# Rotary rotation with its halves swapped first: another order of operations on VectorE and GpSimd

## The chip, the cores and the metric

The kernel runs as one program on the eight cores of one Trainium2 chip. Two cores share a batch row of the input and compute one half of its tokens each; no core talks to another. The metric is the device time of the slowest core, in microseconds (us). PE is TensorE, DVE is VectorE, ACT is ScalarE, POOL is GpSimd, SP is SyncE.

## What is computed

A small attention layer and a stack of six layers of windowed attention and gated feed-forward run on the same normalised input; the two results are multiplied and added to the input. Nearly all of the time is in the stack. What matters here is the rotation of queries and keys in each of its six layers:

```python
q = q * cos * scale + rotate_half(q) * sin * scale      # rotate_half(x): [-x2, x1]
k = k * cos * inv + rotate_half(k) * sin * inv
out = local_attention(q, k, v)          # windows of 32, each with the window before it
...
for i in range(DEPTH):                  # DEPTH = 6
    x = attn_layer(shift_tokens(x), ...) + x
    x = ffn_layer(shift_tokens(x), ...) + x
```

## The kernel before, in words

Channels lie on the partitions, tokens along the free dimension. Each layer's windows are cut into two *parts*: an even one (8 windows less the layer's number) and an odd one (6 windows). Each part has two *items*, the two groups of 8 heads. There are 24 items, and a part of layer L+1 needs the feed-forward result of the same part of layer L.

Every engine runs its own program in order. The main loop goes through *slots*: in slot i, each engine carries out the marks that stand in row i mod 4 of its list in the table ORDER. I call these rows kinds 0 to 3. A slot works on several items at once: it projects and rotates item i+1, scores item i, and finishes item i-1. In slots of kinds 0 and 2 (even) the output projection and the residual (y) of a part come too, in slots of kinds 1 and 3 (odd) the hidden layer of the part before, whose result (z) is what the next part's projections wait for.

The rotation of an item has these steps, each once for the queries and once for the keys. ScalarE copies the projection from PSUM with a scale (`project`, L724; marks q, k). VectorE multiplies the copy by the cosines (`cosine`, L954; cq, ck), into qr or kr. GpSimd multiplies the copy by the sines (`sine`, L1229; uq, uk), into a tile in temps. VectorE swaps the halves of that product in place, across partitions (`swap`, L963, STREAM_SHUFFLE; hq, hk). GpSimd adds it to qr or kr (`join`, L1238; jq, jk). TensorE's scores wait for both joins.

Around it stand, on VectorE: the norm of queries and keys in four links (`norms`, mark n: L970, L976, then L892 and its followers, which end in a transpose into rk_row), the score product (w0, w1: L993 and L996), the transposes of the weights (t0, t1), the residual (y, from L1038) and the gate (G). On GpSimd: the outer product of the norms (W, L1248), which w0 needs, and the normalisation of the outputs (n0, n1, L1257), which the output projection on TensorE needs. On ScalarE, the roots of the norm (mark r) stand before the Gelu table (L790) in its order.

The signs of the rotation stand in the sine table: rows whose partner is swapped have opposite signs. All of these tiles are float32 in SBUF, 768 columns per item in an odd part, and 128 columns for each window in an even part.

Of the kernel before, what the change touches and what calls it, by code (L numbers as in the profile page):

```python
# [16 lines left out]
W = 32  # L17
# [48 lines left out]
         "G g0 g1 g2 X E0 q sq k sk E1 v r k+ q+ sq+ E0+ E1+",  # L66
         "ce sk v L r",
         "G g0 g1 g2 X Z E0 q sq k sk E1 v r k+ q+ sq+ E0+"),
    DVE=("T0 T1 w0 cq w1 hq y hk ck t0 t1 s s d d d d n n T0+ n n n n",
# [3 lines left out]
    POOL=("n0 uq n1 uk jq jk n0+ W",  # L73
          "uq uk jq n1 jk W n0+",
          "uq n1 uk jk jq W n0+",
          "uq uk jq jk W n1"))


# [8 lines left out]
def gated_stack_kernel(nc, x, wq0, wl0, wk0, wv0, vec0, wog0, qkv, wo, par, w1, w2,  # L87
                       rot, mask, const, flag, out):
    f32, bf16 = mybir.dt.float32, mybir.dt.bfloat16
    ALU, ACT, AX = mybir.AluOpType, mybir.ActivationFunctionType, mybir.AxisListType  # L90

    ctx = ExitStack()
    with ctx:
# [40 lines left out]
        qE, kE, uq, uk, sqq, sqk = (temps[:, n].rearrange("p (k t) -> p k t", k=GP) for n in range(6))  # L134
# [53 lines left out]
        def sems(name, n=2):  # L188
# [12 lines left out]
        a_sT, a_exp, a_pv, a_raw, a_rT, a_den, a_rec, a_on, a_acc, a_out = (  # L201
            sem(n) for n in ("a_sT", "a_exp", "a_pv", "a_raw", "a_rT", "a_den", "a_rec", "a_on", "a_acc", "a_out"))

        xa_lo, xa_hi, xf_lo, xf_hi, zf, yf = (sem(n) for n in ("xa_lo", "xa_hi", "xf_lo", "xf_hi", "zf", "yf"))
        q_mm, k_mm, v_mm, q_ev, k_ev, v_ev = (sem(n) for n in ("q_mm", "k_mm", "v_mm", "q_ev", "k_ev", "v_ev"))
        sq_ok, cos_ok, u_ok, sh_ok, r_ok = (sems(n) for n in ("sq_ok", "cos_ok", "u_ok", "sh_ok", "r_ok"))
# [29 lines left out]
        def need(eng, s, n):  # L236

            if n > 0:
                eng.wait_ge(s, n)
# [448 lines left out]
        def _(act):  # L688
# [7 lines left out]
            for g in range(4):  # L696
                r = slice(32 * g, 32 * g + 32)
# [20 lines left out]
            def project(i, t):  # L718
                part, _, _, ka, _, e = place(i)
                n, src = (e - ka) * W, (bQ, bK)[t].rearrange("p (k t) -> p k t", k=GP)  # L720
                act.wait_ge((q_mm, k_mm)[t], i + 1)
                need(act, cos_ok[t], i)
                need(act, u_ok[t], i)
                act.activation((qE, kE)[t][:, :, 0:n], src[:, :, 0:n], ACT.Identity,  # L724
                               scale=scale(part // 2, t)).then_inc((q_ev, k_ev)[t], 1)

# [106 lines left out]
            for lot in range(8):  # L833
                if lot >= 2:
                    act.wait_ge(a_pv, lot - 1)
                for c in range(4):
                    n = 4 * lot + c
# [16 lines left out]
        def _(v):  # L854
# [93 lines left out]
            def cosine(i, t):  # L948
                _, g, par, ka, _, e = place(i)
                n = (e - ka) * W  # L950
                v.wait_ge((q_ev, k_ev)[t], i + 1)
                need(v, s_mm, 2 * i - 2)
                dst = qr[par][:, :, 0:n] if t == 0 else kr[g][:, :, W * ka:W * e]
                v.tensor_tensor(dst, (qE, kE)[t][:, :, 0:n],  # L954
                                rot_sb[:, 2 * t:2 * t + 1, W * ka:W * e].broadcast_to([128, GP, n]), ALU.mult).then_inc(cos_ok[t], 1)

            SWAP = [(i + 16) % 32 for i in range(32)]

            def swap(i, t):
                _, _, _, ka, _, e = place(i)  # L960
                a = (uq, uk)[t][:, :, 0:(e - ka) * W]
                v.wait_ge(u_ok[t], i + 1)
                v.stream_shuffle(a, a, SWAP).then_inc(sh_ok[t], 1)  # L963

            def norms(i):

# [137 lines left out]
            def on(chain, n=1):  # L1104
                def take(k):
                    if (chain, k) not in chains:
# [5 lines left out]
                         cq=(cosine, 1, 0), ck=(cosine, 1, 1), hq=(swap, 1, 0), hk=(swap, 1, 1),  # L1112
                         t0=(turn, 0, 0), t1=(turn, 0, 1), n=(on(norms), 1), nn=(on(norms, 99), 0), n9=(on(norms, 99), 1),
                         s=(on(sums), 0), ss=(on(sums, 99), -1), s9=(on(sums, 99), 0))
# [4 lines left out]
            v.wait_ge(ld_rot, 16)  # L1119
            def first_item():  # L1120

                swap(0, 0)
                yield
                cosine(0, 1)
                yield
                swap(0, 1)
                yield
                yield from norms(0)

# [28 lines left out]
            def inverse_sums(g):  # L1158
# [9 lines left out]
                v.transpose(rden.rearrange("p (w c) -> p w c", c=32), bcast(rq0[:], 32)).then_inc(a_rec, 1)  # L1168
                yield

            cosine(0, 0)
            first = first_item()
            run(first, 2)
            v.wait_ge(a_vmm, 1)
            v.wait_ge(ones_v, 1)
            v.tensor_copy(V32[:, :, :, 0:DH], bank(7).rearrange("p (k h c) -> p k h c", k=KT, c=DH)).then_inc(a_v, 1)
            for g in range(H // HG):
                chain = maxima(g - 1) if g else iter(())
                for j in range(MT):
                    n = turns.index((g, j))  # L1180
# [25 lines left out]
        def _(pool):  # L1206
# [17 lines left out]
            def sine(i, t):  # L1224
                _, _, _, ka, _, e = place(i)
                n = (e - ka) * W
                pool.wait_ge((q_ev, k_ev)[t], i + 1)
                need(pool, r_ok[t], i)
                pool.tensor_tensor((uq, uk)[t][:, :, 0:n], (qE, kE)[t][:, :, 0:n],  # L1229
                                   rot_sb[:, 2 * t + 1:2 * t + 2, W * ka:W * e].broadcast_to([128, GP, n]), ALU.mult).then_inc(u_ok[t], 1)  # L1230

            def join(i, t):
                _, g, par, ka, _, e = place(i)
                n = (e - ka) * W
                pool.wait_ge(cos_ok[t], i + 1)
                pool.wait_ge(sh_ok[t], i + 1)
                r = qr[par][:, :, 0:n] if t == 0 else kr[g][:, :, W * ka:W * e]
                pool.tensor_tensor(r, r, (uq, uk)[t][:, :, 0:n], ALU.add).then_inc(r_ok[t], 1)  # L1238

            def outer(i):  # L1240

# [133 lines left out]
```

## Time and profile before

| | before |
|---|---|
| median of 3 runs | 526.92 us (524.18 to 527.16) |
| profiled execution: time, span of its slowest core | 524.9 us, 523.1 us |
| spans of the eight cores | 512.7 to 523.1 us |
| PE busy | 424.6 us (81%) |
| DVE busy | 364.9 us (70%), 870 instructions |
| ACT busy | 273.5 us (52%) |
| POOL busy | 272.3 us (52%), 183 instructions |
| sines (L1229), 48 | 95.4 us, mean 1998 ns |
| swaps (L963), 48 | 47.9 us, mean 1001 ns |

No engine is busy throughout, so the shares do not say what bounds the kernel. The loop is a chain through all four engines, and the way to read it is slot by slot: which wait ends last there. The first 94 us or so belong to the small attention layer and the start of the stack; after it come the slots, some 16 to 17 us each in the middle of the run.

### The profile page before, as it was taken

Reading aid. Unit: us, or ns where it says so; the run is one execution under the profiler, and the core shown is the slowest. Engines: PE = TensorE matmul, PEld = TensorE weight load, DVE = VectorE, ACT = ScalarE, POOL = GpSimd, SP = SyncE. Lnnn points to the kernel's source line nnn. Section 1 sums busy time; section 2 is a strip of 40 time slices with the busy share of each in tenths; the row PEclk is TensorE's granted clock in tenths of the full one; section 3 lists DMA queues with packets and bytes.
Section 4 is the critical chain, followed back from the end, with each engine's and each line's share of the span. In section 5 each row is a group of like instructions: output and inputs, shape, how many; then the busy total and the mean of one; then the engine's idle time right before and its main releaser. Section 6 shows DMA issues by size and latency. Waiting matters only on the chain.

```text
span 523.1 us, 20814 instructions; the slowest of 8 cores (512.7 to 523.1 us)
## 1 busy us (share of the span) xinstructions
PE 424.6 (81%) x8841; PEld 324.2 (62%) x8841; DVE 364.9 (70%) x870; ACT 273.5 (52%) x825; POOL 272.3 (52%) x183
## 2 busy tenths in 40 slices
PE   3736989788799898888988788878989798898874
PEld 1511335577677677676776676766768677686663
DVE  5558772957958859877869688687774877658533
ACT  3310465635665565574656656566554664546424
POOL 6342001739648738648367484664825757157410
PEclk9766599889999899998999999999987899878778
DMA  7761000111111111111111111111211121000000
GB/s 167 181 146 52 1 2 2 33 33 34 34 43 44 32 33 49 38 51 32 33 33 48 44 49 44 33 47 44 59 31 33 32 60 44 3 1 3 4 1 11
DMA packets 20087, 21.72 MB, mean 42 GB/s; under 512 B 1973, under 2 KB 18660, under 8 KB 19876
## 3 DMA queue, kind: packets, MB, share of 16 engines
q1 hardware_dynamic: 19888, 19.74, 13.8%
q8 instruction: 70, 1.15, 0.9%
q10 hardware_dynamic: 108, 0.66, 0.8%
q14 instruction: 21, 0.17, 0.1%
HBM read 18.67 MB, written 0.52 MB: 37 GB/s over the span
## 4 chain that ended last, share of the span: by engine, by line
issue 34%; POOL 21%; PE 21%; DVE 17%; DMA 4%; ACT 2%; SPq 0%; POOLq 0%; DVEq 0%; ACTq 0%
PE PS L373 20%; POOL temps L1229 8%; POOL oT L1257 4%; POOL kr L1238 4%; POOL qr L1238 3%; DVE temps L963 3%; DVE qr L954 2%; POOL weights L1248 2%; DVE kr L954 2%; DVE mx L1182 2%; DMA kst<-kst 2%; DMA kst<-oT 1%; DVE temps L993 1%; DVE xf L1038 1%; DVE xf L1040 1%
## 5 line engine op out<-in xcount | busy, mean ns | idle before, releaser
L1229 POOL TENSOR_TENSOR temps<-temps,rot_sb 128x768 f32<-128x768 f32 (+5 forms) x48 | 95.4, 1998 | 89.4 <-ACT temps L724 89.4
L747 ACT ACTIVATE temps<-temps,low 128x64 f32<-128x64 f32 x256 | 85.6, 339 | 39.2 <-DVE low L996 39.1
L373 PE MATMUL PS<-V,temps 32*32 32x64 f32 x4064 | 71.1, 221 | 18.0 <-DVE temps L1003 9.4
L373 PE MATMUL PS<-xa,slab 128*128 128x192 f32 (+5 forms) x384 | 78.8, 359 | 7.0 <-issue 3.4
L373 PEld LDWEIGHTS PS<-V,temps 32*32 32x32 f32 x4064 | 63.1, 109 | 30.3 <-issue 23.0
L724 ACT ACTIVATE temps<-PS,par_all 128x768 f32<-128x768 f32 (+5 forms) x48 | 41.9, 874 | 71.6 <-PE PS L373 67.2
L373 PEld LDWEIGHTS PS<-xa,slab 128*128 128x128 f32 x384 | 67.7, 210 | 12.6 <-issue 6.9
L1257 POOL TENSOR_TENSOR oT<-oT,rd_row 128x384 f32<-128x384 f32 (+4 forms) x48 | 50.3, 1052 | 24.4 <-DVE oT L1023 24.4
L1238 POOL TENSOR_TENSOR kr<-kr,temps 128x768 f32<-128x768 f32 (+5 forms) x24 | 41.9, 1746 | 38.5 <-DVE kr L954 31.1
L1248 POOL TENSOR_TENSOR weights<-rk_row,rn 128x768 f32<-128x768 f32 (+4 forms) x24 | 31.9, 1331 | 38.1 <-DVE rk_row L982 38.1
L954 DVE TENSOR_TENSOR qr<-temps,rot_sb 128x768 f32<-128x768 f32 (+5 forms) x24 | 32.9, 1372 | 23.2 <-ACT temps L724 23.2
L747 ACT ACTIVATION_READ_ACCUMULATOR temps<-temps,low 128x1 f32 x256 | 48.9, 191 | 0.0
L963 DVE STREAM_SHUFFLE temps<-temps 128x768 f32<-128x768 f32 (+5 forms) x48 | 47.9, 1001 | 0.0
L373 PE MATMUL PS<-oT,wo_sb 128*128 128x192 f32 (+4 forms) x192 | 37.4, 337 | 10.3 <-POOL oT L1257 10.2
L373 PE MATMUL PS<-slab,xa 128*32 128x128 f32 x1104 | 40.4, 289 | 4.2 <-ACT temps L732 4.2
L1238 POOL TENSOR_TENSOR qr<-qr,temps 128x768 f32<-128x768 f32 (+5 forms) x24 | 42.9, 1787 | 1.4 <-DVE temps L963 1.4
L373 PE MATMUL PS<-kr,qr 64*32 64x64 f32 (+1 forms) x2048 | 41.0, 226 | 2.6 <-issue 2.6
L373 PE MATMUL PS<-temps,const_sb 128*64 128x192 f32 (+5 forms) x384 | 38.6, 345 | 3.5 <-ACT temps L732 3.5
L373 PEld LDWEIGHTS PS<-kr,qr 64*32 64x32 f32 x2048 | 32.6, 111 | 10.8 <-issue 9.2
L373 PEld LDWEIGHTS PS<-oT,wo_sb 128*128 128x128 f32 x192 | 29.7, 195 | 14.5 <-POOL oT L1257 12.7
L373 PE MATMUL PS<-xc,w_sb 128*128 128x192 f32 (+9 forms) x144 | 28.5, 337 | 12.0 <-DVE hid L1078 8.9
L993 DVE TENSOR_TENSOR temps<-PS,weights 128x384 f32<-128x384 f32 (+4 forms) x48 | 24.4, 509 | 19.5 <-PE PS L373 17.0
(123 smaller groups left out, 694.2 us busy)
## 6 DMA issues: line engine op xcount, KB each, us to landing
slab<-qkv SPq DMA_DIRECT2D x40, 192.0 KB, 2.3
wo_sb<-wo SPq DMA_DIRECT2D x10, 256.0 KB, 3.0
w_sb<-w SPq DMA_DIRECT2D x6, 341.0 KB
slab<-qkv SPq DMA_DIRECT2D x1, 1536.0 KB, 11.3
rot_sb<-rot SPq DMA_DIRECT2D x1, 896.0 KB, 13.2
kst<-kst SPq DMA_DIRECT2D x2, 384.0 KB
w_sb<-w SPq DMA_DIRECT2D x6, 128.0 KB
slab<-scr_q ACTq DMA_DIRECT2D x3, 216.0 KB
```

The costliest lines, as they stand in the source:

```text
L373: return pe.matmul(o, l, r, start=start, stop=stop, **k)
L724: act.activation((qE, kE)[t][:, :, 0:n], src[:, :, 0:n], ACT.Identity, scale=scale(part // 2, t)).then_inc((q_ev, k_ev)[t], 1)
L747: n = act.activation(seg, seg, ACT.Exp, bias=low[:, par, p, w:w + 1], scale=-1.0, accum_out=psums[:, par, p, w:w + 1])
L954: v.tensor_tensor(dst, (qE, kE)[t][:, :, 0:n], rot_sb[:, 2 * t:2 * t + 1, W * ka:W * e].broadcast_to([128, GP, n]), ALU.mult).then_inc(cos ...
L963: v.stream_shuffle(a, a, SWAP).then_inc(sh_ok[t], 1)
L993: v.tensor_tensor(mine, bank(4 + p)[:, 0:64 * nq].rearrange("p (w c) -> p w c", c=64), weights[:, p, 0:nq, :], ALU.mult).then_inc(x_ok, 1)
L1038: v.tensor_tensor(xf[64:128, W * qa + 1:W * e + 1], bF[0][64:128, 0:n], xT[64:128, c:c + n], ALU.add).then_inc(yf if fix else xf_hi, 1)
L1182: v.tensor_reduce(mx0[:, g, j:j + 1], bank(4 + n % 3), AX.X, ALU.max).then_inc(a_mx, 1)
L1229: pool.tensor_tensor((uq, uk)[t][:, :, 0:n], (qE, kE)[t][:, :, 0:n], rot_sb[:, 2 * t + 1:2 * t + 2, W * ka:W * e].broadcast_to([128, GP, n ...
L1238: pool.tensor_tensor(r, r, (uq, uk)[t][:, :, 0:n], ALU.add).then_inc(r_ok[t], 1)
L1248: pool.tensor_tensor(weights[:, :, 0:nq, :], rows, rn[:, par, 0:2, qa - ka:e - ka].unsqueeze(3).broadcast_to([128, 2, nq, 2 * W]), ALU.mul ...
L1257: pool.tensor_tensor(a, a, rd_row[:, par, p, 0:nq].rearrange("p w c -> p (w c)").unsqueeze(1).broadcast_to([128, 2, W * nq]), ALU.mult).th ...
```

## The change

VectorE now swaps the halves of ScalarE's copy, into the tile in temps. GpSimd then multiplies the swapped tile by the sines in place, and joins it. As the swap now comes ahead of the signed table, the product has the opposite sign, and the join subtracts. ScalarE may overwrite its copy once the swap and the cosine have read it, where it waited for the sine and the cosine. In even slots the keys come first, and both cosines move behind y. In odd slots both swaps stand ahead of the cosine of the queries. The first item's steps are reordered in the same way, and one wait is added for the second item's keys.

```diff
-    DVE=("T0 T1 w0 cq w1 hq y hk ck t0 t1 s s d d d d n n T0+ n n n n",
-         "T1 G0 G1 G2 w0 z w1 u cq hq t0 hk n n ck t1 s s n n n n",
+    DVE=("T0 T1 w0 hk w1 hq y cq ck t0 t1 s s d d d d n n T0+ n n n n",
+         "T1 G0 G1 G2 w0 z w1 u hq hk cq t0 n n ck t1 s s n n n n",
...
-    POOL=("n0 uq n1 uk jq jk n0+ W",
+    POOL=("n0 uk n1 uq jq jk n0+ W",
           "uq uk jq n1 jk W n0+",
-          "uq n1 uk jk jq W n0+",
+          "uk n1 uq jq jk W n0+",
           "uq uk jq jk W n1"))
...
-                need(act, u_ok[t], i)
+                need(act, sh_ok[t], i)
...
+                if (i, t) == (1, 1):
+                    v.wait_ge(a_on, 4)
...
             def swap(i, t):
...
-                v.wait_ge(u_ok[t], i + 1)
-                v.stream_shuffle(a, a, SWAP).then_inc(sh_ok[t], 1)
+                n = (e - ka) * W
+                v.wait_ge((q_ev, k_ev)[t], i + 1)
+                need(v, r_ok[t], i)
+                v.stream_shuffle((uq, uk)[t][:, :, 0:n], (qE, kE)[t][:, :, 0:n], SWAP).then_inc(sh_ok[t], 1)
...
             def sine(i, t):
...
-                pool.wait_ge((q_ev, k_ev)[t], i + 1)
-                need(pool, r_ok[t], i)
-                pool.tensor_tensor((uq, uk)[t][:, :, 0:n], (qE, kE)[t][:, :, 0:n],
+                pool.wait_ge(sh_ok[t], i + 1)
+                pool.tensor_tensor((uq, uk)[t][:, :, 0:n], (uq, uk)[t][:, :, 0:n],
...
             def join(i, t):
...
-                pool.wait_ge(sh_ok[t], i + 1)
+                pool.wait_ge(u_ok[t], i + 1)
...
-                pool.tensor_tensor(r, r, (uq, uk)[t][:, :, 0:n], ALU.add).then_inc(r_ok[t], 1)
+                pool.tensor_tensor(r, r, (uq, uk)[t][:, :, 0:n], ALU.subtract).then_inc(r_ok[t], 1)
```

VectorE, in the kind-1 slot of the middle layers whose rotation starts at 264 us of the trace, from the first rotation step on. Before:

```order
L954 TENSOR_TENSOR qr<-temps,rot_sb 128x4x192
L963 STREAM_SHUFFLE temps<-temps 128x4x192
L1003 STREAM_TRANSPOSE temps<-temps 128x320
L963 STREAM_SHUFFLE temps<-temps 128x4x192
L970 STREAM_TRANSPOSE ss_t<-PS 128x192
L976 TENSOR_SCALAR root_a<-ss_t 128x4x6
L954 TENSOR_TENSOR kr<-temps,rot_sb 128x4x192
```

The same place of the changed kernel:

```order
L966 STREAM_SHUFFLE temps<-temps 128x4x192 x2
L956 TENSOR_TENSOR qr<-temps,rot_sb 128x4x192
L1006 STREAM_TRANSPOSE temps<-temps 128x320
L973 STREAM_TRANSPOSE ss_t<-PS 128x192
L979 TENSOR_SCALAR root_a<-ss_t 128x4x6
L956 TENSOR_TENSOR kr<-temps,rot_sb 128x4x192
```

Both swaps moved ahead of the cosine of the queries; the norm's first links (L970, L976) now follow the transpose t0 directly.

VectorE in the kind-2 slot behind it, from w0 to the cosine of the keys; L1038 to L1045 are y. Before:

```order
L993 TENSOR_TENSOR temps<-PS,weights 128x384
L996 TENSOR_REDUCE low<-temps 128x6
L954 TENSOR_TENSOR qr<-temps,rot_sb 128x4x192
L993 TENSOR_TENSOR temps<-PS,weights 128x384
L996 TENSOR_REDUCE low<-temps 128x6
L963 STREAM_SHUFFLE temps<-temps 128x4x192
L1038 TENSOR_TENSOR xf<-PS,xT 64x160
L1040 TENSOR_TENSOR xf<-PS,xT 64x160
L1030 TENSOR_SCALAR xf<-xf,flag_sb 64x1
L1045 TENSOR_TENSOR xT<-PS,xT 128x160
L963 STREAM_SHUFFLE temps<-temps 128x4x192
L954 TENSOR_TENSOR kr<-temps,rot_sb 128x4x192
```

The same place of the changed kernel:

```order
L996 TENSOR_TENSOR temps<-PS,weights 128x384
L999 TENSOR_REDUCE low<-temps 128x6
L966 STREAM_SHUFFLE temps<-temps 128x4x192
L996 TENSOR_TENSOR temps<-PS,weights 128x384
L999 TENSOR_REDUCE low<-temps 128x6
L966 STREAM_SHUFFLE temps<-temps 128x4x192
L1041 TENSOR_TENSOR xf<-PS,xT 64x160
L1043 TENSOR_TENSOR xf<-PS,xT 64x160
L1033 TENSOR_SCALAR xf<-xf,flag_sb 64x1
L1048 TENSOR_TENSOR xT<-PS,xT 128x160
L956 TENSOR_TENSOR qr<-temps,rot_sb 128x4x192
L956 TENSOR_TENSOR kr<-temps,rot_sb 128x4x192
```

A swap (of the keys) stands where the cosine of the queries stood, and both cosines stand behind y.

GpSimd in the same kind-2 slot, with the semaphores each instruction waits for (index 0 is the queries', 1 the keys'; q_ev and k_ev are ScalarE's copies, sh_ok the swaps, u_ok the sines, cos_ok the cosines). Before:

```order
L1229 TENSOR_TENSOR temps<-temps,rot_sb 128x4x192 [waits r_ok0,q_ev]
L1257 TENSOR_TENSOR oT<-oT,rd_row 128x320 [waits rr_ok,o_ev]
L1229 TENSOR_TENSOR temps<-temps,rot_sb 128x4x192 [waits r_ok1,k_ev]
L1238 TENSOR_TENSOR kr<-kr,temps 128x4x192 [waits sh_ok1,cos_ok1]
L1238 TENSOR_TENSOR qr<-qr,temps 128x4x192 [waits sh_ok0,cos_ok0]
```

The same place of the changed kernel:

```order
L1230 TENSOR_TENSOR temps<-temps,rot_sb 128x4x192 [waits sh_ok1]
L1258 TENSOR_TENSOR oT<-oT,rd_row 128x320 [waits rr_ok,o_ev]
L1230 TENSOR_TENSOR temps<-temps,rot_sb 128x4x192 [waits sh_ok0]
L1239 TENSOR_TENSOR qr<-qr,temps 128x4x192 [waits u_ok0,cos_ok0]
L1239 TENSOR_TENSOR kr<-kr,temps 128x4x192 [waits u_ok1,cos_ok1]
```

The keys come first, each sine waits for a swap on VectorE, and the joins wait for GpSimd's own sines and for the cosines. TensorE's order is unchanged.

## Rows read from the trace of the kernel before

**Rows 1.** Waits, whole core: who waits <- for whom: us in total, times, longest.
```profile
POOL kr L1238 <- DVE kr L954: 31.1, 21, 3.3
...
DVE temps L963 <- POOL temps L1229: 24.2, 23, 2.3
```

**Rows 2.** Timeline, GpSimd, kind-1 and kind-2 slot: start, duration, instruction, count, [idle before].
```profile
264.18 4.39 POOL L1229 TENSOR_TENSOR temps<-temps,rot_sb 128x768 f32<-128x768 f32 x2 [7.26 <-ACT temps L724]
268.53 1.82 POOL L1238 TENSOR_TENSOR qr<-qr,temps 128x768 f32<-128x768 f32 x1
270.30 0.86 POOL L1257 TENSOR_TENSOR oT<-oT,rd_row 128x320 f32<-128x320 f32 x1
272.06 1.81 POOL L1238 TENSOR_TENSOR kr<-kr,temps 128x768 f32<-128x768 f32 x1 [0.89 <-DVE kr L954]
275.10 1.48 POOL L1248 TENSOR_TENSOR weights<-rk_row,rn 128x768 f32<-128x768 f32 x1 [1.23 <-DVE rk_row L982]
...
277.35 1.82 POOL L1229 TENSOR_TENSOR temps<-temps,rot_sb 128x768 f32<-128x768 f32 x1
279.12 1.58 POOL L1257 TENSOR_TENSOR oT<-oT,rd_row 128x320 f32<-128x320 f32 x1
```

**Rows 3.** Timeline, VectorE, the same two slots.
```profile
264.14 0.96 DVE L954 TENSOR_TENSOR qr<-temps,rot_sb 128x768 f32<-128x768 f32 x1 [2.11 <-ACT temps L724]
...
266.83 1.05 DVE L963 STREAM_SHUFFLE temps<-temps 128x768 f32<-128x768 f32 x1
...
269.94 0.45 DVE L976 TENSOR_SCALAR root_a<-ss_t 128x24 f32<-128x24 f32 x1
270.31 1.68 DVE L954 TENSOR_TENSOR kr<-temps,rot_sb 128x768 f32<-128x768 f32 x1
...
273.03 0.88 DVE L892 TENSOR_TENSOR root_t<-root_a,rn 128x24 f32<-128x24 f32 x1
...
276.68 0.56 DVE L993 TENSOR_TENSOR temps<-PS,weights 128x384 f32<-128x384 f32 x1 [0.86 <-PE PS L373]
...
277.74 2.24 DVE L954 TENSOR_TENSOR qr<-temps,rot_sb 128x768 f32<-128x768 f32 x1
...
282.02 0.33 DVE L1038 TENSOR_TENSOR xf<-PS,xT 64x160 f32<-64x160 f32 x1
```

**Rows 4.** Timeline, ScalarE, kind-1 slot: the copy of the keys.
```profile
264.69 0.91 ACT L724 ACTIVATE temps<-PS,par_all 128x768 f32<-128x768 f32 x1
```

**Rows 5.** Timeline, TensorE: layer 0, last projection matmuls, a gap among small matmuls.
```profile
35.58 1.44 PE L373 MATMUL PS<-kst,slab 96*128 96x512 bf16 x3 [8.78 <-DMA kst<-kst]
...
280.76 0.81 PE L373 MATMUL PS<-oT,wo_sb 128*128 128x160 f32 x4 [1.25 <-POOL oT L1257]
...
289.21 1.38 PE L373 MATMUL PS<-V,temps 32*32 32x64 f32 x82 [1.25 <-issue]
```

**Rows 6.** Timeline, GpSimd, kind-1 slots: normalises that waited for the key cosine.
```profile
122.65 1.95 POOL L1257 TENSOR_TENSOR oT<-oT,rd_row 128x448 f32<-128x448 f32 x1
...
403.86 1.40 POOL L1257 TENSOR_TENSOR oT<-oT,rd_row 128x192 f32<-128x192 f32 x1
```

**Rows 7.** Timeline, VectorE, kind-1 slots: key cosines that waited, first and last of three.
```profile
199.23 1.81 DVE L954 TENSOR_TENSOR kr<-temps,rot_sb 128x768 f32<-128x768 f32 x1
...
468.35 1.41 DVE L954 TENSOR_TENSOR kr<-temps,rot_sb 128x768 f32<-128x768 f32 x1
```

**Rows 8.** Timeline, GpSimd, kind-0 slot at 309 us: the normalises.
```profile
308.69 1.96 POOL L1257 TENSOR_TENSOR oT<-oT,rd_row 128x384 f32<-128x384 f32 x2
...
312.10 1.59 POOL L1257 TENSOR_TENSOR oT<-oT,rd_row 128x384 f32<-128x384 f32 x1
```

**Rows 9.** Timeline, VectorE, the same kind-0 slot: y, and L976.
```profile
314.70 0.36 DVE L1038 TENSOR_TENSOR xf<-PS,xT 64x192 f32<-64x192 f32 x1 [0.27 <-PE PS L373]
...
320.25 0.18 DVE L976 TENSOR_SCALAR root_a<-ss_t 128x20 f32<-128x20 f32 x1
```

**Rows 10.** Timeline, ScalarE, behind that kind-0 slot: the load of the Gelu table.
```profile
320.96 1.28 ACT L790 ACT_TABLE_LOAD   x1
```

More of the change, by code:

```diff
@@ L960, in swap @@
                 _, _, _, ka, _, e = place(i)
-                a = (uq, uk)[t][:, :, 0:(e - ka) * W]
-                v.wait_ge(u_ok[t], i + 1)
-                v.stream_shuffle(a, a, SWAP).then_inc(sh_ok[t], 1)
+                n = (e - ka) * W
+                v.wait_ge((q_ev, k_ev)[t], i + 1)
+                need(v, r_ok[t], i)
+                v.stream_shuffle((uq, uk)[t][:, :, 0:n], (qE, kE)[t][:, :, 0:n], SWAP).then_inc(sh_ok[t], 1)
             def norms(i):
@@ L1120, in first_item @@
             def first_item():
-                swap(0, 0)
+                swap(0, 1)
                 yield
                 cosine(0, 1)
-                yield
-                swap(0, 1)
                 yield
@@ L1169, in inverse_sums @@
                 yield
+            swap(0, 0)
             cosine(0, 0)
```

4 rows, old and new, of the table DVE are left out of this document.

## Prediction

> **What bounds the kernel now.** I read the waits over the whole core first. GpSimd stands 31.1 us in front of key joins until VectorE's cosine product is done, and VectorE 24.2 us in front of swaps until GpSimd's sine product is done [rows 1]. These two waits are what the change works on, so the question is whether they end a slot. For that I read GpSimd and VectorE over one kind-1 slot and the kind-2 slot behind it [rows 2, 3].
>
> The reader is to see one thing there first: VectorE's cosine products and GpSimd's instructions exclude each other. At 264.14 the cosine of the queries takes 0.96, and GpSimd's two sines, begun 0.04 behind it, take 4.39 together; at 277.74 the cosine takes 2.24, because a sine is running until 279.17, and then it is the normalise behind that sine that takes 1.58 instead of 0.86 [rows 2, 3]. So one sine alone is (4.39 - 0.75) / 2 = 1.8 and one cosine 0.9 to 0.95. L976 and L892 on VectorE wait in the same way: they end at 270.39 and 273.91, just behind the joins that end at 270.35 and 273.87. The swap does not wait: 1.05 at 266.83 while a sine runs.
>
> With that, the kind-1 slot is a nearly closed chain over this pair: cosine, sine, sine, query join to 270.35, normalise to 271.16, key cosine to 271.99, key join to 273.87, L892 to 273.91, its followers and W at 275.10, which is 1.19 behind L892 [rows 2, 3]. W ends at 276.58, and VectorE's first score product (w0) starts at 276.68. In the kind-2 slot GpSimd goes on with a sine and the normalise that ends at 280.70; the last matmuls of the output projection follow it at 280.76, and y starts at 282.02 [rows 2, 3, 5]. GpSimd's order is thus what the next input hangs on, and idle time elsewhere is not.
>
> **The change, part by part.** *Kind-1 slots (six).* The work is the same, but a sine now cannot begin before a swap has ended. Swap of the queries 264.14 to 265.19; sine 0.07 later (as the key join at 272.06 follows the cosine's end at 271.99), 265.26 to 267.06. ScalarE's copy of the keys ends at 265.60 [rows 4], so the second swap takes 265.65 to 266.70, beside the sine and free. The cosine of the queries waits for the first sine: 267.06 to 267.96. Second sine 267.96 to 269.76. L976, two short transposes behind the cosine, is held until that sine's end. Then VectorE's key cosine and GpSimd's query join both want the pair. The trace has this contest six times, with a normalise in the join's place: in two the normalise is the one that waited, 1.95 and 1.40 [rows 6]; in four the cosine waited, one at 270.31 with 1.68 [rows 3], the others from 1.81 to 1.41 [rows 7].
> If GpSimd wins: query join 269.8 to 271.6, key cosine to 272.5, normalise to 273.35, key join to 275.15. L892 stood 1.04 behind the key cosine's end (271.99 to 273.03), so it comes at 273.54, just after the key join began, and waits to 275.2; W 1.19 later, at 276.4 instead of 275.10: +1.3. If VectorE wins: key cosine to 270.7, query join to 272.5, L892 behind it, normalise to 273.4, key join to 275.2, and W right behind: +0.15. Four to two: (4 x 1.3 + 2 x 0.15) / 6 = 0.92 a slot, 5.5 in six.
> The page "SBUF — State Buffer" of the Trainium skill (section "Who interferes with whom") says that whoever issues first has the shared pair for the whole instruction. Taken strictly, GpSimd, whose join is queued while VectorE is still in L976, would win all six: 7.8 instead of 5.5. Two of the six rows speak against that. I go by the count of the rows.
>
> *Kind-2 slots (six).* VectorE's first product pair ends where the cosine began, at 277.74. Now the swap of the keys stands there: to 278.77, free of the pair. GpSimd's sine starts at 278.85 instead of 277.35 and ends at 280.65; the normalise behind it, no longer held, ends at 281.5 instead of 280.70; the last projection matmuls (0.81) [rows 5] end at 282.37, and y starts at 282.4 instead of 282.02. It moves by less than the normalise, since before it was the second swap that y waited for. Then come two cosines where a swap and a cosine stood, of the same length. +0.35, 2.1 in six. What the slot gains, VectorE free 1.2 earlier behind the first swap (2.24 less 1.03), goes to w1 and the exponentials; those are no part of the chain above, which is why I count it as nothing. If they were, it would be the whole matter (first rival).
>
> *Kind-3 slots with the kind-0 slot behind them (five pairs).* Even parts have 1024 to 384 columns; I take the middle pair, 640, and scale: a swap 1.05 x 640 / 768 = 0.88, a sine or join 1.5, a cosine 0.78. If GpSimd wins the contest, W and with it the two normalises at 308.69 move by 1.3 x 640 / 768 = 1.1 and end at 311.7 instead of 310.65. The swap of the keys, behind w0, is over by 312.2; the sine ends at 313.75, and the next normalise (0.9) at 314.65 instead of 313.69 (312.10 + 1.59) [rows 8]: +0.95. If VectorE wins, W does not move, the swap ends at 311.87, the sine at 313.45, the normalise at 314.3: +0.6. Four to two gives 0.83. In a kind-0 slot the joins now come behind y (314.70) [rows 9]: y at 315.3, 1.2 for its three instructions, two cosines to 318.05, two joins to 321.05. L976 at 320.25, which before ran alone in 0.18, then ends at 321.2 instead of 320.43, and ScalarE's roots and the Gelu table behind them (320.96) [rows 10] follow: 0.77 where 0.6 came in. So 0.95 to 1.0 a pair; 4.8 in five.
>
> *At nothing.* The first item's swaps and products lie in the wait for the layer-0 keys, whose first matmul starts at 35.58 behind a DMA [rows 5]; without that cover they would cost a swap or two, 1 to 2.5 us. ScalarE waits for the swap in place of the sine, which comes earlier now; its copies follow the matmuls in any case. The subtraction costs what the addition did. TensorE's order is the same, and no DMA moves.
>
> **Sum.** 5.5 + 2.1 + 4.8 = 12.4. The profiled execution took 524.9 us (span 523.1 and 1.8 around it): 537.3. The median of the three runs, 526.92, lies 2.0 above that execution, so I put the forecast between, at 538. With GpSimd winning every contest: 7.8 + 2.1 + 5 x 1.1 = 15.4, 540.3 (542.3 against the median). With VectorE winning all: 0.9 + 2.1 + 5 x 0.75 = 6.8, 531.7.
>
> **Rivals.** *Faster.* VectorE's queue is what ends the even slots. It is full there, and it loses the long cosine: 1.2 less in 11 even slots is 13; against it stand the odd slots' 5.5, together -7.5, about 518. For it speaks the 24.2 us of waiting that goes away [rows 1]. It decides if y does not wait for the normalise; against it, the projection's last matmuls start 0.06 behind the normalise's end in the rows [rows 5]. Chance 0.13.
> *No change.* VectorE wins most contests, and what remains (6.8) is taken up by TensorE, which has gaps that nothing in the profile explains, as the 1.25 us in front of 289.21, between y and the hidden layer [rows 5]. If such a gap is a date and not a distance, it swallows the 0.35 of a kind-2 slot and half of the 0.95: about 2 left, 527 to 529. Against it, the gap lies inside a run of small matmuls, and would then move along. Chance 0.22.
> *Slower, as summed,* 0.65, with a range of its own of 531 to 544.
>
> **How the numbers follow.** Two runs of this kernel differ by up to 0.6% (524.18 to 527.16), so about 1% is what a measurement can tell from no change; the borders are 521.7 and 532.2. The likeliest case lies above the upper one but for its lowest edge, the second inside, the first rival below the lower one: faster 0.13, same 0.22, slower 0.65. The range leaves out the faster case (0.13) and a little of each edge: 523 to 544.
>
> **What would show it.** Of the changed kernel: in kind-1 slots the first sine starts about 1.1 us behind ScalarE's query copy, and from there to W's start about 11 us pass, so from the copy's end about 12 where 11.0 passed; L892 ends with a key join in about four of six; in kind-2 slots the normalise ends 3.75 us behind w0's pair of instructions where 2.95 passed (277.74 to 280.70); swaps keep 1.05. GpSimd's wait for the key cosine should nearly vanish from the waits in the odd slots and come back as a wait for swaps. I am wrong if W comes no later in the odd slots, if y comes before the normalise is out of the way, or if the slower slots are made good between y and the next input.

## The result, and the profile of the changed kernel

| | before | after |
|---|---|---|
| median, measured together on one chip | 527.04 us (4 runs) | 540.62 us (4 runs) |
| ratio | | 1.0213, interval 1.0137 to 1.0288 |
| profiled execution: time, span of its slowest core | 524.9, 523.1 us | 539.67, 537.7 us (core 0) |
| spans of the eight cores | 512.7 to 523.1 us | 524.7 to 537.7 us |

The changed kernel is slower by about 2%: the interval lies above 1, and does not tell on which side of 2% the loss is. Two of its four executions (541.57 and 552.66) fall into a slower state, so the ratio goes by the other two (533.5 and 539.67), by which the change costs some 11 us where the medians differ by 13.6. The forecast was 538.0 in a range of 523 to 544.

The waits of the whole core, in the columns of [rows 1]:

```profile
POOL temps L1230 <- DVE temps L966: 121.1, 26, 12.1
...
POOL weights L1249 <- DVE rk_row L985: 45.3, 24, 13.0
...
DVE temps L966 <- ACT temps L724: 30.3, 23, 3.5
...
POOL qr L1239 <- DVE qr L956: 17.4, 11, 3.2
```

Both waits of [rows 1] are gone, the 31.1 us for the key cosine and the 24.2 us of the swaps for the sines. In their place GpSimd waits for swaps, and in front of 11 query joins for the cosine of the queries (17.4 us); the 121.1 us also hold the idle time before a slot, which stood on ScalarE's copies before (89.4 us in front of the sines). So this list shows where the waiting moved and not what it costs. That is read in the slots. ScalarE's copy of the queries, then GpSimd, core 0, kind-1 and kind-2 slot, answering to [rows 2]:

```profile
267.77 0.90 ACT L724 ACTIVATE temps<-PS,par_all 128x768 f32<-128x768 f32 x1 [2.11 <-PE PS L373]
```

```profile
269.80 4.33 POOL L1230 TENSOR_TENSOR temps<-temps,rot_sb 128x768 f32<-128x768 f32 x2 [8.31 <-DVE temps L966]
274.08 2.62 POOL L1239 TENSOR_TENSOR qr<-qr,temps 128x768 f32<-128x768 f32 x1
276.67 0.86 POOL L1258 TENSOR_TENSOR oT<-oT,rd_row 128x320 f32<-128x320 f32 x1
277.49 1.80 POOL L1239 TENSOR_TENSOR kr<-kr,temps 128x768 f32<-128x768 f32 x1
280.08 1.47 POOL L1249 TENSOR_TENSOR weights<-rk_row,rn 128x768 f32<-128x768 f32 x1 [0.79 <-DVE rk_row L985]
...
284.27 1.82 POOL L1230 TENSOR_TENSOR temps<-temps,rot_sb 128x768 f32<-128x768 f32 x1 [1.90 <-DVE temps L966]
286.06 0.85 POOL L1258 TENSOR_TENSOR oT<-oT,rd_row 128x320 f32<-128x320 f32 x1
```

And VectorE in the same two slots, answering to [rows 3]:

```profile
268.72 1.01 DVE L966 STREAM_SHUFFLE temps<-temps 128x768 f32<-128x768 f32 x1
...
270.21 1.07 DVE L966 STREAM_SHUFFLE temps<-temps 128x768 f32<-128x768 f32 x1
271.15 1.30 DVE L956 TENSOR_TENSOR qr<-temps,rot_sb 128x768 f32<-128x768 f32 x1
...
273.17 0.99 DVE L979 TENSOR_SCALAR root_a<-ss_t 128x24 f32<-128x24 f32 x1
274.09 0.94 DVE L956 TENSOR_TENSOR kr<-temps,rot_sb 128x768 f32<-128x768 f32 x1
...
276.08 0.66 DVE L892 TENSOR_TENSOR root_t<-root_a,rn 128x24 f32<-128x24 f32 x1
276.78 0.79 DVE L895 SCALAR_TENSOR_TENSOR root_t<-root_t,rn 128x24 f32<-128x24 f32 x1
277.60 1.73 DVE L898 SCALAR_TENSOR_TENSOR rn<-root_t,rn 128x24 f32<-128x24 f32 x1
279.36 0.64 DVE L985 STREAM_TRANSPOSE rk_row<-rn 128x192 f32<-128x192 f32 x2
...
283.18 1.01 DVE L966 STREAM_SHUFFLE temps<-temps 128x768 f32<-128x768 f32 x1
...
287.81 0.33 DVE L1041 TENSOR_TENSOR xf<-PS,xT 64x160 f32<-64x160 f32 x1 [1.63 <-PE PS L373]
```

In the kind-1 slot the first sine starts 1.13 behind the copy's end at 268.67, as it must wait for a swap. W starts 11.41 behind that end, where 11.0 passed. The contest behind the second sine goes to VectorE: the key cosine takes its plain 0.94, and the query join, which alone takes 1.8, takes 2.62. Then three of VectorE's small links are held in turn, each by one GpSimd instruction: L892 ends with the query join (276.74 and 276.70), L895 with the normalise (277.57 and 277.53), L898 with the key join (279.33 and 279.29). In [rows 3] only L892 was held; in the kernel before, the two links behind it took 0.18 each, and W could follow:

```profile
273.94 0.18 DVE L895 SCALAR_TENSOR_TENSOR root_t<-root_t,rn 128x24 f32<-128x24 f32 x1
274.17 0.18 DVE L898 SCALAR_TENSOR_TENSOR rn<-root_t,rn 128x24 f32<-128x24 f32 x1
```

The costliest groups of the page show the same (its columns: line, operation, tiles, count, busy time, mean ns of one, idle time before it):

```profile
L1239 POOL TENSOR_TENSOR qr<-qr,temps 128x768 f32<-128x768 f32 (+5 forms) x24 | 57.4, 2391 | 17.6 <-DVE qr L956 17.4
L1258 POOL TENSOR_TENSOR oT<-oT,rd_row 128x384 f32<-128x384 f32 (+4 forms) x48 | 43.4, 909 | 15.3 <-DVE oT L1026 15.3
```

The query joins have grown from a mean of 1787 ns to 2391, the normalises fallen from 1052 to 909: the join is now what waits for the key cosine. In the kind-2 slot the normalise ends at 286.91, which is 3.73 behind the pair of score instructions (the swap of the keys starts behind it, at 283.18); y follows the last projection matmuls behind it.

To see what this costs over the run, each profiled execution is divided at fixed events (the end of the query copy, the start of W, of y, and of z's last instruction), and the mean taken over the eight cores, which adds up. Differences in us; for the experiments see below:

| stretch | predicted | after less before | odd slots old, less before | even slots old, less before | after less before, both with extra matmuls |
|---|---|---|---|---|---|
| kind 1: query copy to W, 6 | +5.5 | +3.3 | +0.1 | +2.9 | +2.8 |
| kind 2: W to y, 6 | +2.1 | +3.4 | +2.6 | +0.4 | +3.2 |
| kind 3: query copy to W, 5 | +4.8 with the next row | +2.2 | 0.0 | +2.3 | +2.2 |
| kind 0: W over y to z, 5 | | +0.8 | +0.3 | +0.6 | -1.5 |
| other stretches of the loop | 0 | +0.8 | | | 0.0 |
| last layer: z to copy, y to the end | 0 | +3.4 | | | +1.3 |
| ahead of the second W | 0 | -0.6 | | | +0.6 |
| sum | +12.4 | +13.3 | | | +8.6 |

A single stretch behind y differs by 1 us and more between cores of one execution, in part because of TensorE's clock (below); the query copy to W repeats from core to core within about 0.15 in the first four kind-1 slots of these two kernels.

### The profile page after: what moved, and what is told of

It reads as the page before. It is cut to its first block, busy times and chain, and to the rows that moved or that the text cites. A ratio compares the mean times of both kernels' runs of the same rounds, so it can differ in the third digit from the quotient of the medians.

```text
span 537.7 us, 20815 instructions; the slowest of 8 cores (524.7 to 537.7 us)
## 1 busy us (share of the span) xinstructions
PE 432.8 (80%) x8841; PEld 328.5 (61%) x8841; DVE 374.6 (70%) x870; ACT 273.0 (51%) x825; POOL 277.7 (52%) x183
## 4 chain that ended last, share of the span: by engine, by line
PE 37%; DVE 22%; issue 18%; POOL 13%; ACT 6%; DMA 4%; SPq 0%; DVEq 0%; POOLq 0%; ACTq 0%
PE PS L373 37%; POOL temps L1230 5%; POOL oT L1258 4%; POOL kr L1239 2%; DVE temps L966 2%; DVE mx L1184 2%; DVE kr L956 2%; ACT temps L724 2%; DMA kst<-oT 2%; DMA kst<-kst 2%; POOL weights L1249 1%; DVE hid L1081 1%; DVE rn L898 1%; DVE temps L1006 1%; ACT hid L800 1%
## 5 line engine op out<-in xcount | busy, mean ns | idle before, releaser
L1230 POOL TENSOR_TENSOR temps<-temps,rot_sb 128x768 f32<-128x768 f32 (+5 forms) x48 | 93.4, 1954 | 121.3 <-DVE temps L966 121.1
L373 PE MATMUL PS<-V,temps 32*32 32x64 f32 x4064 | 69.1, 217 | 17.5 <-issue 9.6
L373 PEld LDWEIGHTS PS<-V,temps 32*32 32x32 f32 x4064 | 61.2, 106 | 29.1 <-issue 26.3
L1239 POOL TENSOR_TENSOR qr<-qr,temps 128x768 f32<-128x768 f32 (+5 forms) x24 | 57.4, 2391 | 17.6 <-DVE qr L956 17.4
L1258 POOL TENSOR_TENSOR oT<-oT,rd_row 128x384 f32<-128x384 f32 (+4 forms) x48 | 43.4, 909 | 15.3 <-DVE oT L1026 15.3
L373 PE MATMUL PS<-oT,wo_sb 128*128 128x192 f32 (+4 forms) x192 | 42.0, 367 | 9.7 <-POOL oT L1258 9.6
L373 PE MATMUL PS<-kr,qr 64*32 64x64 f32 (+1 forms) x2048 | 45.4, 241 | 2.3 <-issue 2.3
L373 PEld LDWEIGHTS PS<-kr,qr 64*32 64x32 f32 x2048 | 36.4, 121 | 11.4 <-issue 9.8
L373 PEld LDWEIGHTS PS<-oT,wo_sb 128*128 128x128 f32 x192 | 33.6, 222 | 15.1 <-POOL oT L1258 12.9
L373 PEld LDWEIGHTS PS<-slab,xa 128*32 128x32 f32 x1104 | 30.2, 116 | 14.8 <-ACT temps L724 7.4
```

Source lines behind the costliest of these rows:

```text
L373: return pe.matmul(o, l, r, start=start, stop=stop, **k)
L1230: pool.tensor_tensor((uq, uk)[t][:, :, 0:n], (uq, uk)[t][:, :, 0:n], rot_sb[:, 2 * t + 1:2 * t + 2, W * ka:W * e].broadcast_to([128, GP, n ...
L1239: pool.tensor_tensor(r, r, (uq, uk)[t][:, :, 0:n], ALU.subtract).then_inc(r_ok[t], 1)
L1258: pool.tensor_tensor(a, a, rd_row[:, par, p, 0:nq].rearrange("p w c -> p (w c)").unsqueeze(1).broadcast_to([128, 2, W * nq]), ALU.mult).th ...
```

## The experiments

**One kind of slot back.** The old rotation in odd slots (kinds 1 and 3), and in even slots, each in the changed kernel. The main edits for the odd slots (item i is rotated in slot i-1):

```diff
 def swap(i, t):
 ...
+    if i % 2 == 0:
+        v.wait_ge(u_ok[t], i + 1)
+        a = (uq, uk)[t][:, :, 0:n]
+        v.stream_shuffle(a, a, SWAP).then_inc(sh_ok[t], 1)
+        return
...
-         "T1 G0 G1 G2 w0 z w1 u hq hk cq t0 n n ck t1 s s n n n n",
+         "T1 G0 G1 G2 w0 z w1 u cq hq t0 hk n n ck t1 s s n n n n",
```

> Only the odd slots go back to the old rotation (sine on GpSimd first, swap of its product, old order of marks); even slots stay changed. Theory A (both slots lose: in odd slots W starts about 0.45 us later from ScalarE's query copy, in even slots y about 0.4 later behind W; TensorE's clock in the last layers does the rest): W returns to 11.0 us behind the query copy in kind-1 slots, 5 to 6 us come back of the 13, 533 to 535, ratio 1.012 to before. Theory B (the whole loss is in the odd slots): 527, ratio 1.00. Theory C (the whole loss is in the even slots): 540, ratio 1.02.

Measured: 531.3 us, ratio to the kernel before 1.0131, interval 1.0072 to 1.019.

> Only the even slots go back (old rotation for the items rotated there, queries first, one cosine ahead of y); odd slots stay changed. Theory A: y comes 0.4 us sooner behind W in each even slot, 4 to 5 us come back, 535, ratio 1.015. Theory B: 540, ratio 1.02. Theory C: 527, ratio 1.00.

Measured: 532.03 us, ratio 1.0133, interval 1.0078 to 1.0189. Each half of the change costs 1.3%, and the columns of the table above show that each costs it in its own stretches: with the odd slots old the query copy to W is back to +0.1 and 0.0, and W to y is not; with the even slots old it is the other way round. Odd slots alone or even slots alone don't explain the loss.

**The normalise ahead of the sines in even slots.** In GpSimd's rows of kinds 0 and 2:

```diff
-    POOL=("n0 uk n1 uq jq jk n0+ W",
+    POOL=("n0 n1 uk uq jq jk n0+ W",
...
-          "uk n1 uq jq jk W n0+",
+          "n1 uk uq jq jk W n0+",
```

> The changed kernel with one mark moved: on GpSimd, the normalise n1 stands ahead of the sine of the keys in even slots. Theory A (y waits for that normalise, which waits for a sine, which waits for a swap): the normalise starts at once, the projection ends about 2.5 us sooner and y starts 1.2 to 1.6 us sooner, then right behind the second swap; 11 even slots give 13 us back, 527, ratio 1.00 or a little under. Rival (VectorE's queue ends the even slots, as the faster rival of the prediction said): y does not move, 540, ratio 1.02.

Measured: 525.99 us, ratio 0.9988, interval 0.9939 to 1.0037: no loss is left to be seen. Only GpSimd's order changed, and against the changed kernel W to y is shorter by 6.4 in the six kind-2 slots and by 6.0 in the five kind-0 slots (mean of the eight cores). So y did hang on the normalise, and the rival that VectorE's queue ends the even slots of the changed kernel falls. The move leaves the odd slots as they were: against the kernel before, the query copy to W is still longer by 2.8 and 2.2.

**Both: odd slots old, even slots new with the normalise first.**

> Both edits together: odd slots with the old rotation, even slots with the swap first, keys first, both cosines behind y, and the normalise n1 ahead of the sines. Theory A: the two gains add, 5 to 6 and 13 from 540: 521 to 523, ratio 0.99, faster than both kernels. Theory B: 514 (13 and 13). Rival (queue): 527 to 535.

Measured: 520.17 us, ratio 0.9907, interval 0.9875 to 0.9939, faster than both kernels. GpSimd and VectorE in the kind-2 slot of this version (core 7 of its run with the extra matmuls described below, which are on TensorE alone; normalise L1279, sine L1251, join L1260, y L1055; L904 and L907, at the end of the kind-1 slot, are L895 and L898 of the changed kernel):

```profile
276.93 1.47 POOL L1270 TENSOR_TENSOR weights<-rk_row,rn 128x768 f32<-128x768 f32 x1 [1.23 <-DVE rk_row L999]
278.36 1.69 POOL L1279 TENSOR_TENSOR oT<-oT,rd_row 128x320 f32<-128x320 f32 x2
280.67 3.79 POOL L1251 TENSOR_TENSOR temps<-temps,rot_sb 128x768 f32<-128x768 f32 x2 [0.63 <-DVE temps L980]
285.36 2.47 POOL L1260 TENSOR_TENSOR qr<-qr,temps 128x768 f32<-128x768 f32 x1 [0.89 <-DVE qr L965]
```

```profile
275.78 0.18 DVE L904 SCALAR_TENSOR_TENSOR root_t<-root_t,rn 128x24 f32<-128x24 f32 x1
275.99 0.18 DVE L907 SCALAR_TENSOR_TENSOR rn<-root_t,rn 128x24 f32<-128x24 f32 x1
...
281.55 1.03 DVE L980 STREAM_SHUFFLE temps<-temps 128x768 f32<-128x768 f32 x1
282.61 0.33 DVE L1055 TENSOR_TENSOR xf<-PS,xT 64x160 f32<-64x160 f32 x1
```

W to y takes 5.68 here, 6.92 in [rows 2, 3] and 7.73 after. The normalise fits into the time in which GpSimd would wait for the swap, and the sines follow their swaps. y then stands directly behind the second swap, which ends at 282.58. In the kind-1 slot the two links take 0.18 each, held by nothing.

**The same move in the kernel before**, with y ahead of the swap on VectorE (the rows of kind 0; kind 2 likewise):

```diff
-    DVE=("T0 T1 w0 cq w1 hq y hk ck ...",
+    DVE=("T0 T1 w0 cq w1 y hq hk ck ...",
...
-    POOL=("n0 uq n1 uk jq jk n0+ W",
+    POOL=("n0 n1 uq uk jq jk n0+ W",
```

> The kernel before, rotation unchanged, with the normalise n1 ahead of the sine of the queries on GpSimd in even slots, and y ahead of the swap of the queries on VectorE. Theory N (in even slots the new rotation is worth nothing of its own; what gains is the normalise not standing behind a sine): y starts 1.4 to 1.7 us sooner behind W, as in the combined kernel, 515 to 520, ratio 0.98 to 0.99. Theory R (the new rotation is what allows it: with the old one, the cosine and the normalise get in each other's way, and the second swap and the joins come later): 524 to 528, ratio 0.995 to 1.005.

Measured: 525.8 us, ratio 1.0026, interval 0.9983 to 1.0069. y comes earlier, by 7.0 in kind-2 and 5.0 in kind-0 slots, but from y to z 5.5 and 8.1 more pass, and the gain is spent. GpSimd, kind-2 slot:

```profile
277.13 1.47 POOL L1248 TENSOR_TENSOR weights<-rk_row,rn 128x768 f32<-128x768 f32 x1 [1.23 <-DVE rk_row L982]
278.56 1.69 POOL L1257 TENSOR_TENSOR oT<-oT,rd_row 128x320 f32<-128x320 f32 x2
280.20 4.30 POOL L1229 TENSOR_TENSOR temps<-temps,rot_sb 128x768 f32<-128x768 f32 x2
286.50 1.81 POOL L1238 TENSOR_TENSOR kr<-kr,temps 128x768 f32<-128x768 f32 x1 [1.99 <-DVE kr L954]
```

In the old rotation the swaps stand behind the sines and, here, behind y, and the joins behind those: here they start 9.4 behind W (286.50 less 277.13), where they start 8.4 behind it in the version above (285.36 less 276.93). That alone does not account for the loss. In three of the first five kind-2 slots z is within 0.1 as early behind W as in that version (mean of the eight cores); most is lost in the kind-0 slots, where z comes 0.6 a slot later than in the kernel before. Which wait ends last there was not followed. In this form the old rotation gains nothing from the move; another place of y or of the swaps in it was not tried.

**Without the last links of the norms.** L892, L895 and L898, which refine the roots of the norms, are left out of both kernels (four links become one).

> The changed kernel without the three links at L892, L895 and L898 (the refinement step of the norms' roots is left out; ScalarE's value stands). Theory L (in the odd slots these links, with two inputs in SBUF, wait for GpSimd's normalise and key join, so W comes 0.8 us behind the join's end): W moves to right behind the key join, 0.7 us sooner: 10.7 us behind the query copy in kind-1 slots where 11.4 to 11.5 passed; some 6 to 8 us shorter in all. Rival (the links don't wait, W hangs on the transposes and VectorE's queue): 0.3 us sooner, 3 us in all.

Measured: 521.99 us, ratio 0.9974, interval 0.9938 to 1.0011. W does move to right behind the key join, 10.3 to 10.9 behind the query copy, but the kernel gets shorter by 2.4% of the time before (from 1.0213), more than either theory said.

> The kernel before without the same three links (the refinement of the norms' roots is left out). Theory L: W goes right behind the key join as well, 1.1 us sooner: 9.85 us behind the query copy in kind-1 slots where 11.0 passed, 512 to 516 in all; the distance to the changed kernel without links grows from 0.43 to 0.8 to 1.0 us a kind-1 slot, which is then the swap ahead of the first sine (1.05) alone. Rival: both kernels gain the same, and the distance stays at 0.4.

Measured: 507.97 us, ratio 0.9702, interval 0.9634 to 0.977, below the 512 to 516 of theory L too. By the stretches of the table, the query copy to W gives 10.7 us in the odd slots of the changed order and 12.2 in those of the old one, and the stretch ahead of the second W another 2 to 3, which neither expectation had counted. The distance between the two orders does not shrink without the links; it is 14.0 us, 2.7% of the time before, where it is 2.1% with them. GpSimd in the kind-1 slot, the changed order without links, then the old order without links:

```profile
263.67 4.32 POOL L1229 TENSOR_TENSOR temps<-temps,rot_sb 128x768 f32<-128x768 f32 x2 [10.63 <-DVE temps L966]
...
271.34 1.81 POOL L1238 TENSOR_TENSOR kr<-kr,temps 128x768 f32<-128x768 f32 x1
273.11 1.47 POOL L1248 TENSOR_TENSOR weights<-rk_row,rn 128x768 f32<-128x768 f32 x1
```

```profile
263.93 1.81 POOL L1237 TENSOR_TENSOR kr<-kr,temps 128x768 f32<-128x768 f32 x1 [0.89 <-DVE kr L954]
265.69 1.48 POOL L1247 TENSOR_TENSOR weights<-rk_row,rn 128x768 f32<-128x768 f32 x1
```

Now W stands right behind the key join in both, and the query copy to W is 0.77 to 0.92 longer in the changed order, in the six kind-1 slots (mean of the eight cores); with the links it is 0.44 to 0.78. Without the links the swap of 1.0 ahead of the first sine is thus nearly fully paid. With them about half of it is hidden, since W waits for the links in both kernels, but less in the changed one: 1.23 behind the key join in the kernel before [rows 2], 0.79 in the changed kernel.

**The contest.** In the kernel before, the key cosine waited behind the query join for GpSimd's normalise in 34 of 48 kind-1 slots (six slots, eight cores; the profiled core showed the 4 of 6 of the prediction). In the changed kernel it waited in none of 48. To see whether GpSimd's instruction decides, the normalise was put back into the contest:

```diff
-          "uq uk jq n1 jk W n0+",
+          "uq uk n1 jq jk W n0+",
```

> The changed kernel with one move: in kind-1 slots GpSimd's normalise stands ahead of the query join, so that the contest behind the second sine is again normalise against key cosine, as in the kernel before, where GpSimd won most of them. Theory F (the kind of GpSimd's instruction decides who gets the pair): GpSimd wins most, key cosines of 1.4 to 1.9 behind the sine in place of 0.95. Theory T (what VectorE does right ahead decides: a tensor_scalar held by the sine here, transposes there): VectorE wins all, key cosines stay at 0.95 on all cores, and query copy to W stays at 11.1 to 11.6, since the sum of GpSimd's work is the same. Time: 540 to 542 by T, 541 to 546 by F.

Measured: 538.76 us, ratio 1.0271, interval 1.0225 to 1.0318. GpSimd and then VectorE in a kind-1 slot (core 4):

```profile
276.41 1.68 POOL L1258 TENSOR_TENSOR oT<-oT,rd_row 128x320 f32<-128x320 f32 x1
```

```profile
275.68 0.81 DVE L979 TENSOR_SCALAR root_a<-ss_t 128x24 f32<-128x24 f32 x1
276.41 0.94 DVE L956 TENSOR_TENSOR kr<-temps,rot_sb 128x768 f32<-128x768 f32 x1
```

VectorE wins again, on all cores and in all 48, so what GpSimd brings to the contest does not decide it. W comes 11.3 to 11.9 behind the query copy, a little later than the 11.1 to 11.6 that theory T gave. The reason that the expectation gave for the other theory was wrong all the same: ahead of the key cosine VectorE has the same tensor_scalar in both kernels, L976 there [rows 3] and L979 here. With the old rotation in odd slots GpSimd wins again, 39 of 48. What differs is what ran on GpSimd ahead of the contest (a query join before, a sine now) and how VectorE got there (L976 was held until it took 0.42 to 0.46 in the kernel before, whichever engine won then, and L979 until it took 0.78 to 1.12 in the changed kernel); which of these decides was not tried and stays open.

**Extra matmuls where TensorE's clock falls.** In the last layers of the changed kernel some cores show TensorE at the lower of its two levels (1.2 GHz), which is the 0.50 here; windows of core 0: length, busy time and count of each engine, granted clock, share of DMA, GB/s:

```profile
460.00:464.00 4.00, 2.47 (x13) 1.85 (x13) 2.74 (x11) 2.50 (x6) 1.42 (x2) 1.00 0.01 2
464.00:468.00 4.00, 3.56 (x57) 2.63 (x57) 1.94 (x6) 2.75 (x8) 0.00 (x0) 0.66 0.01 2
468.00:472.00 4.00, 4.00 (x18) 4.00 (x19) 1.19 (x5) 0.00 (x0) 0.00 (x0) 0.50 0.00 0
```

The third hidden block and the projection of the queries, which falls into this stretch, on core 0 and on core 5 of the same execution:

```profile
463.05 0.85 PE L373 MATMUL PS<-xc,w_sb 128*85 128x192 f32 x4 [1.53 <-DVE hid L1081]
...
470.10 5.47 PE L373 MATMUL PS<-xa,slab 128*128 128x192 f32 x16
```

```profile
457.51 0.85 PE L373 MATMUL PS<-xc,w_sb 128*85 128x192 f32 x4 [1.53 <-DVE hid L1081]
...
462.37 2.85 PE L373 MATMUL PS<-xa,slab 128*128 128x192 f32 x16
```

TensorE had been idle for 1.53 of the window from 460, in front of the third hidden block, before the clock fell. The same 1.53 stand in front of that block on core 5, which kept the higher level there, so this gap alone does not decide it. From z to the next query copy 6.02 pass on core 0 and 3.23 on core 5 (z9 in the expectations: the z of part 9, ahead of the last odd part); six of eight cores show the longer time after, two before. The theory was that the change loses time here as well. The extra matmuls, whose results are not used, lie in such gaps, three before the first scores of a kind-2 slot and two before the third hidden block:

```diff
+                if p == 0 and i % 4 == 2 and i >= 14:
+                    for _ in range(3):
+                        mm(bF[0][:, 0:192], mean_all[:], const_sb[:, 0:192])
...
+                    if part >= 6 and part < PARTS - 1:
+                        for _ in range(2):
+                            mm(bQ[:, 0:192], mean_all[:], const_sb[:, 0:192])
```

> The changed kernel with seven slots' worth of extra matmuls in late gaps of TensorE, results unused: three (128 x 192) ahead of the first scores in the kind-2 slots from item 14 on, two ahead of the third hidden block from part 6 on. Theory K (4 to 5 us of the 13 come from TensorE's clock, at 1.2 GHz for stretches of the last two layers that follow such gaps): the granted clock from 440 us on rises, the projection of the queries in the last kind-1 slot takes 2.9 instead of 5.5 us on nearly all cores, 535 to 537, ratio 1.015, and a narrower spread. Rival (the clock falls for another reason, or its stretches are not on the chain): 540 or more, ratio 1.02 to 1.03.

Measured: 529.76 us, ratio 1.0127, interval 1.0073 to 1.018, below the 535 to 537 of theory K. That looked like a confirmation, so the same matmuls went into the kernel before and into the fastest version.

> The kernel before with the same extra matmuls. Theory K: the kernel before has the lower clock behind z9 on two of eight cores, so it gains less than the changed kernel did: 520 to 524 where it has 525. If it gains the same 10 (515), the clock's part is no property of the change, and the distance between the two kernels is that of the order alone. Rival: 525, no change, or slower by the matmuls themselves.

Measured: 518.07 us, ratio 0.9889, interval 0.9844 to 0.9934.

> The version with the old rotation in odd slots and the new one, n1 first, in even slots (520.2 where the kernel before had 525.0), and the extra matmuls as well: three 128x192 before the first scores of kind-2 slots from item 14 on, two before the third hidden block from part 6 on; their results are not used. Theory K (stretches at the lower clock in the last layers cost time beside the rotation's order, in any of these kernels): about 515, since fewer cores lose those stretches here than in the changed kernel, where the same matmuls gave back some 10; z9 to the query copy 3.2 on at least seven cores and y9 to z9 at 11.9. Rival (the matmuls help only a kernel whose VectorE work is late): 520, no change against that version.

Measured: 515.7 us, ratio 0.983, interval 0.9779 to 0.9882, the fastest of all. z to the copy stayed at 3.2 on six cores and not seven. The matmuls take 1.1% off the kernel before, which is clear of its interval. They take 0.8% off the changed kernel (1.0127 against 1.0213) and off the fastest version (0.983 against 0.9907); these are differences of two ratios, the first inside its intervals and the second hardly outside. So time at the lower clock can be had back, but not only in the changed kernel, and it is not the main reason for the slowdown: with the matmuls in both, the two orders still stand 1.0127 to 0.9889, which is 2.4%.

The runs do not say, though, that the clock is the same in both orders. Over the executions that the ratios use, the mean granted clock of the eight cores is 0.916 in the changed kernel with the normalise ahead of the query join and 0.928 in the kernel before beside it, 0.928 and 0.940 without the links, 0.931 and 0.938 with the matmuls. So the changed order, in these three forms, stands longer at the lower clock; with one kind of slot back, or with the normalise first in even slots, it does not (0.923 to 0.927, where the kernel before has 0.925). What that costs was not separated. The first three rows of the table hold 8.9 of its 13.3 us, and the query copy to W repeats from core to core; the clock's part is to be looked for mainly in the other 4.4, of which 3.4 lie in the last layer, and 1.3 with the matmuls.

## Why the prediction came out as it did

**The sum, 12.4, came near the measured loss, but its terms were off on both sides, and that they nearly cancel is luck.** Both kinds of slot lose, as forecast; with one kind back, the other still costs 1.3%. In the profiled executions the three terms together measure 9.7, and the other 3.6 of the 13.3 come from stretches that were put at nothing, most of it in the last layer.

**Kind-1 slots, 5.5 forecast, 3.3 measured (0.55 a slot for 0.92).** The step that failed is the contest, "Four to two". VectorE won all 48. The branch in which GpSimd wins, at +1.3, never came. The other branch was priced at +0.15 with "W right behind" the key join, and that failed too. The chain up to the key join's end was some 0.5 shorter than this branch had it: it ends 10.62 behind the copy's end (279.29 less 268.67) in place of 11.1. But W came 0.79 later, because L895 and L898 were held as L892 was. I had priced only the first of the three links against the pair. W stands 11.41 behind the copy where "about 12" was said. The first sine (1.1 behind the copy) and the swap (1.0) came as forecast. L892 ends with GpSimd's query join and not with the key join.

On the Trainium skill's page "SBUF — State Buffer", section "Who interferes with whom", whoever issues first has the pair; as I applied it, GpSimd would have won all. By the trace the starts are 274.08 for the join and 274.09 for the cosine, and the cosine passed undisturbed, so the recorded start does not tell who issued first. That a VectorE instruction with two SBUF inputs contends with GpSimd's reads, as the same section says, agrees with L895 and L898: 0.18 each where no GpSimd instruction runs beside them, 0.79 and 1.73 here.

**Kind-2 slots, 2.1 forecast, 3.4 measured.** The mechanism is the one forecast: the normalise ends 3.73 behind the score pair where 3.75 was said, and y follows the matmuls behind it. In the slot that the prediction worked out, w0 to y grows from 5.35 to 5.70, by the +0.35 that was forecast. Other slots grow by more: the second from 5.41 to 5.94, the last two by 0.45 and 0.57 in the mean of the cores. Scaling one slot to six was thus too low, and on some cores w0 itself comes 0.2 to 0.7 later behind W, waiting for TensorE.

**Pairs of kinds 3 and 0, 4.8 forecast, 3.0 measured, and 0.8 with the extra matmuls.** In the kind-3 slots W comes 0.1 to 0.7 later, between the two branches (0 and 1.1). Here it is not the held links: in the profiled cores the key join ends 0.3 to 0.9 later behind the query copy, where the first sine waits for a swap as well, and W follows it in 0.9 to 1.1 where 1.1 to 1.3 passed. The branch in which VectorE wins had W not moving at all. Behind y the differences have both signs, and their size can't be told from one execution.

**At nothing.** The prologue was free (-0.6 and +0.6). TensorE's clock was not in the sum, without a reason given; 3.4 us lie in the last layer, where six cores stood at the lower clock behind z after and two before, and three variants of the changed kernel show a somewhat lower clock too.

**The rivals.** "Faster" needed y not to wait for the normalise: with the normalise first and the odd slots old, y comes 1.0 to 1.2 earlier behind W than before in the kind-2 slots, and the kernel gains. It was the right mechanism, one move away. "No change" had VectorE winning, which came true, but TensorE's gaps did not take up the rest: from y to z the first four kind-2 slots differ by no more than 0.2, so the gaps moved along.

## What to carry to other kernels

When two engines exclude each other, price every instruction that touches the shared side, the tiny ones too: a link of 0.18 us cost 1.73 here, once per GpSimd instruction that got in between. When a step gains a wait, look for queued work that fits into it: moving the normalise ahead of the sines turned the even slots' half of this change from a loss of 1.3% into a gain of 0.9%. And before a loss is put down to the clock, give the remedy to the kernel before as well; here it gained no less.

## What the runs showed that was not expected

The outcome of a contest for the pair depends on the order of work around it, 34 of 48, 39 of 48 or 0 of 48, while the two instructions themselves stayed the same or did not matter. Behind such a contest the two engines took turns: three links, three GpSimd instructions. And a few unused matmuls of 128x192 in the gaps of the last parts took 1.1% off the kernel before, some 6 us by its ratio; off the two other kernels it was 0.8%, which the intervals hardly tell from nothing.
